# Causal layer's opening: bias tiles of four heads first, the others in the first three steps, and the first stack in two halves

## The chip, the cores and the metric

One Trainium2 chip, one core. The metric is device time in microseconds of one launch; lower is better. The program is one launch that runs eight layers one after the other on activations that stay on chip.

## The reference, cut to what matters

The model is a chain of eight residual layers on x of shape (4, 1024, 128). The change touches the fifth, a causal attention with 16 heads of 8 channels and a relative position bias:

```python
q = heads(x @ Wq + bq); k = heads(x @ Wk + bk); v = heads(x @ Wv + bv)   # heads: (B, 16, T, 8)
q = q * cos + rotate_half(q) * sin
k = k * cos + rotate_half(k) * sin
bias = rel_bias_table[rel_pos_bucket_causal(rel_pos)].transpose(2, 0, 1)  # (16, T, T)
att = (jnp.einsum('bhid,bhjd->bhij', q, k) + bias[None]) * (1.0 / math.sqrt(D))
att = jnp.where(causal[None, None], att, -jnp.inf)
y = jnp.einsum('bhij,bhjd->bhid', jax.nn.softmax(att, axis=-1), v)
return y.transpose(0, 2, 1, 3).reshape(B, T, C) @ Wp + bp
```

The bias depends only on the distance of query and key and is constant from a distance of 128 on, so per head two tiles of 128x128 hold all of it that varies.

## The kernel before, in words

**Steps.** `causal_layer` works in U = 16 steps u: for each of 4 batches, 4 groups of 4 heads (gr = u mod 4). A step has 12 blocks bi of queries and keys. `walk` (L1235) writes out one order of work, and every engine runs `walk` with its own functions, so each engine executes its share of that order strictly in sequence. Before step 0 stands the opening: normalise batch 0 (`turn_x`), project q and k (`project`), split them into three bf16 pieces each and store these to DRAM (`split`), load the stacks of steps 0, 1 and 2 (`stack`), values (`values`), the bias tiles of all four head groups (`turn_bias`, four times), then the row maxima of the first 20 query tiles (`top`, 16 and then 4, called through `maxima`), and between these `lower`, which puts the negated maxima into the stack as three further rows.

**A stack** is the matmul operand of one step: 72 rows of queries and 72 rows of keys (three pieces times three copies times 8 channels) plus 3 rows for the maxima, for 4 heads. `stack(u)` on SyncE (L1430) waits until the pieces are stored, then issues two loads of queries (`c` = the halves of 512 tokens, L1440; 24 rows of DRAM broadcast to 72 partitions) and three loads of keys (L1442; 24 rows each). There are three buffers; `stack(u + 2)` is issued in block 2 of step u from step 1 on.

**Row maxima.** `top(u, t)` (L1628 on TensorE, L1779 on VectorE) multiplies one tile of 128 queries with all its keys and takes the row maximum; the keys of its own and the preceding tile are taken together with the bias `bias_q` (L1792), the far ones without (L1791). Tiles t 0 to 15 are the first 512 queries of the four heads. After 16 tiles `join` and `lower` make the maxima rows: TensorE turns them (L1642), VectorE splits them into three pieces (L1818 to L1823), SyncE writes three rows of 4 KB into the stack (L1447), and `scores(u, 0)` on TensorE waits for that (`mp_loaded`, L1651).

**Scores.** Per block and head TensorE multiplies the stack (L1659); the bias of near blocks is added for even heads by TensorE from three bf16 pieces `bias_kp` (L1663) and for odd heads by VectorE from `bias_kd` (L1805). ScalarE takes the exponential (L1557) into `pt`, and TensorE multiplies with the values (`products`, L1681).

**Bias tiles.** TensorE makes 16 rows of 384 bias values (L1585); SyncE stores them to DRAM (L1452), copies them inside DRAM into the shape [16 heads, 128, 256] with each row shifted by one (`dram_toeplitz`, L1454), and loads that as `bias_q` (L1428, 2 MB). `turn_bias(gr)` transposes eight tiles on TensorE (L1625); ScalarE copies the even heads to bf16 (L1514) and the odd ones to `bias_kd` (L1515); VectorE takes the rest (L1773) into `bias_rest`, which lies in half of `pt`; ScalarE copies that to bf16 (L1517); VectorE takes what is left (L1777). Scores and exponentials of step 0 wait until all four groups are split (`bias_split`, L1556, L1653).

**Queues.** All of this layer's transfers are issued by SyncE, in its own `walk` order, on one DMA queue; a wait on SyncE holds back everything behind it. `load_later_weights` (3 MB for later layers) is issued in `lower(0, 1)`. PSUM slots alternate: `claim(n)` on TensorE waits until the reader of slot n - 2 has freed it. Besides the stacks, the later batches' projections (`project`) and values (`values`) are placed inside steps of the batch before: `project` twice in steps with gr 0 and 1 (blocks 4 and 6), `values` once in steps with gr 2 (block 0).

Of the kernel before, what the change touches and what calls it, by code (L numbers as in the profile page):

```python
# [12 lines left out]
P = 128  # L13
# [1171 lines left out]
def causal_layer(nc, g, wq, bq, wk, bk, wv, bv, wp, bp, table, wq_sw, bq_sw, wk_sw, bk_sw, rope, onehot):  # L1185
# [49 lines left out]
    def walk(turn_x=idle, project=idle, split=idle, values=idle, turn_bias=idle, stack=idle, top=idle, join=idle, lower=idle,  # L1235
# [14 lines left out]
        for gr in range(NG):  # L1250
            turn_bias(gr, n)
            n += 1
# [18 lines left out]
        for u in range(U):  # L1271
            b, gr = u // NG, u % NG
            for bi in range(NB):
# [14 lines left out]
                if bi == 6 and u + 1 < U:  # L1288
                    lower(u + 1, 0, n)
                    n += 1  # L1290
# [31 lines left out]
    with ExitStack() as ctx:  # L1322
# [28 lines left out]
        bias_rest = pt[:, 4:8, :].rearrange("p a (b n) -> p a b n", b=2)  # L1351
# [11 lines left out]
        bias_made, bias_stored, toeplitz_stored, bias_loaded = (s.sem(n) for n in ("bias_made", "bias_stored", "toeplitz_stored", "bias_loaded"))  # L1363
# [9 lines left out]
        stacks_loaded = [s.sem(f"stacks_loaded{k}") for k in range(3)]  # L1373
# [27 lines left out]
        with nc.Block() as block:  # L1401
            @block.sync
            def _(sp):
# [11 lines left out]
                def split(b, side, part):  # L1415
                    made = {0: (0, piece1), 2: (1, piece2), 3: (2, piece3)}
                    if part in made:
                        k, ready = made[part]
                        sp.wait_ge(ready, pieces_made(b, side, len(halves_of(b)) - 1))
                        if side:  # L1420
                            sp.dma_start(dram_pieces[1][b % 2, :, k].rearrange("d h t -> h d t"), piece[:, k, :]).then_inc(pieces_stored[1], 16)
                        else:
                            for c in range(2):
                                sp.dma_start(dram_pieces[0][b % 2, k, :, c].rearrange("d h t -> h d t"),
                                             piece[:, k, c * CHUNK:c * CHUNK + CHUNK]).then_inc(pieces_stored[0], 16)
                    if b == 0 and side == 0 and part == 3:
                        sp.wait_ge(toeplitz_stored, 16)
                        sp.dma_start(bias_q[:], dram_toeplitz.rearrange("h p w -> p h w")).then_inc(bias_loaded, 16)  # L1428

                def stack(u):  # L1430
# [7 lines left out]
                    k_rows = dram_pieces[1][b % 2].rearrange("d c h t -> (d c) h t")[:, heads]  # L1438
                    for c in range(2):
                        sp.dma_start(queries[0:KD, u % 3, c], q_rows[:, c].unsqueeze(1).to_broadcast([NP * D, NP, G4, CHUNK])).then_inc(stacks_loaded[u % 3], 16)  # L1440
# [13 lines left out]
                sp.dma_start(dram_toeplitz, bass.AP(dram_bias.tensor, P - 1, [[384, H], [-1, P], [1, W2]])).then_inc(toeplitz_stored, 16)  # L1454
# [52 lines left out]
            def _(act):  # L1507
                nc.scalar.activation(norm_std[:], g.MV[:, :, 1], ACT.Sqrt, bias=g.eps[:, 0:1]).then_inc(std_ready, 1)

                def turn_bias(gr, n):  # L1510
# [6 lines left out]
                    nc.scalar.activation(bias_kp[:, 1, heads], bias_rest[:, gr], ACT.Copy).then_inc(bias2, 1)  # L1517
# [26 lines left out]
                def scores(u, bi, j0):  # L1544
                    lo, mid, hi = span(*blocks[bi])
                    c0 = blocks[bi][0] * CHUNK
                    for j in range(j0, j0 + 2):
# [7 lines left out]
                        if i == 0:  # L1555
                            act.wait_ge(bias_split, NG)  # L1556
# [19 lines left out]
            def _(pe):  # L1576
# [41 lines left out]
                def turn_bias(gr, n):  # L1618

                    pe.wait_ge(bias_loaded, 16)  # L1620
# [7 lines left out]
                def top(u, t, n):  # L1628
                    j, qt = tile_of(t)
                    if t == 0:  # L1630
                        pe.wait_ge(stacks_loaded[u % 3], (u // 3 + 1) * (2 + NP) * 16)
# [12 lines left out]
                def scores(u, bi, j0):  # L1644
# [7 lines left out]
                    if bi == 0 and j0 == 0:  # L1652
                        pe.wait_ge(bias_split, NG)  # L1653
                        pe.wait_ge(ident_ready, 1)
# [56 lines left out]
            def _(dve):  # L1711
# [57 lines left out]
                def turn_bias(gr, n):  # L1769
# [3 lines left out]
                    nc.vector.tensor_tensor(bias_rest[:, gr], turned[:, 0], bias_kp[:, 0, heads], ALU.subtract).then_inc(bias_rest1, 1)  # L1773
# [3 lines left out]
                    nc.vector.tensor_tensor(bias_kp[:, 2, heads], bias_rest[:, gr], bias_kp[:, 1, heads], ALU.subtract).then_inc(bias_split, 1)  # L1777

                def top(u, t, n):  # L1779
                    j, qt = tile_of(t)  # L1780
                    h = u % NG * G4 + j
                    if t == 0 and u == 0:
# [718 lines left out]
```

## Time and profile before

| | us |
|---|---|
| three runs | 2548.55, 2555.51, 2568.52 |
| median | 2555.51 |
| the profiled execution, its own time | 2549.93 |
| its span, first to last instruction | 2548.2 |
| causal layer's first instructions in that span | 792 |
| first exponential of its step 0 | 852.8 |

The profile is of one execution; the device time exceeds the span by 1.7 us. Times in the rows are from the span's start. "PEld" is TensorE's weight load, PE its matmul, DVE VectorE, ACT ScalarE, POOL GpSimd, SPq the issuing of transfers by SyncE. A row in a timeline may merge consecutive like instructions (x6): its duration then runs from the first to the last.

### The profile page before, as it was taken

Reading aid. Unit: us, or ns where it says so; the run is one execution under the profiler, and the core shown is the slowest. Engines: PE = TensorE matmul, PEld = TensorE weight load, DVE = VectorE, ACT = ScalarE, POOL = GpSimd, SP = SyncE. Lnnn points to the kernel's source line nnn. Section 1 sums busy time; section 2 is a strip of 40 time slices with the busy share of each in tenths; the row PEclk is TensorE's granted clock in tenths of the full one; section 3 lists DMA queues with packets and bytes.
Section 4 is the critical chain, followed back from the end, with each engine's and each line's share of the span. In section 5 each row is a group of like instructions: output and inputs, shape, how many; then the busy total and the mean of one; then the engine's idle time right before and its main releaser. Section 6 shows DMA issues by size and latency. Waiting matters only on the chain. (4 is left out here: it accounts for less than half of the span.)

```text
span 2548.2 us, 70853 instructions
## 1 busy us (share of the span) xinstructions
PE 2142.7 (84%) x26112; PEld 1528.1 (60%) x26112; DVE 1645.6 (65%) x5515; ACT 1436.2 (56%) x3704; POOL 1190.5 (47%) x1203
## 2 busy tenths in 40 slices
PE   6589957679983699899898977948999999999696
PEld 3289954369982234434343435937787888788396
DVE  6733347653325688888788854357888888888532
ACT  5455554255553255555455655537777777777353
POOL 2156654136655030120110002648988888888264
PEclk8689988879995699999999997969999999999798
DMA  4011120001115311121111001123433334333113
GB/s 137 34 40 44 45 89 4 34 24 45 45 40 184 101 45 39 33 51 25 47 33 39 21 2 52 45 82 95 115 106 107 109 108 111 105 110 106 43 43 94
DMA packets 99673, 167.45 MB, mean 66 GB/s; under 512 B 22345, under 2 KB 40456, under 8 KB 98056
## 3 DMA queue, kind: packets, MB, share of 16 engines
q1 hardware_dynamic: 85760, 135.11, 18.5%
q0 software_dynamic: 13568, 27.81, 3.7%
q8 instruction: 216, 3.54, 0.6%
q14 instruction: 121, 0.99, 0.1%
q10 hardware_dynamic: 8, 0.00, 0.0%
HBM read 65.19 MB, written 32.79 MB: 38 GB/s over the span
## 5 line engine op out<-in xcount | busy, mean ns | idle before, releaser
L1557 ACT ACTIVATE ca_pt<-ca_ps 128x512 f32<-128x512 f32 (+3 forms) x768 | 342.5, 492 | 295.8 <-PE ca_ps L1663 120.7
L734 PE MATMUL ffn_ps<-ffn_xst,ffn_up_w 128*128 128x128 f32 x3392 | 421.0, 278 | 0.2 <-issue 0.2
L734 PEld LDWEIGHTS ffn_ps<-ffn_xst,ffn_up_w 128*128 128x128 f32 x3392 | 403.2, 195 | 1.2 <-issue 1.2
L857 DVE TENSOR_TENSOR ffn_hid<-ffn_sg,ffn_ps 128x512 f32<-128x512 f32 x212 | 145.9, 688 | 374.7 <-PE ffn_ps L734 133.7
L576 POOL DMA_INDIRECT ffn_xs<-ffn_x,ffn_token_at x212 | 205.9, 971 | 311.0 <-DVE ffn_token_at L840 166.1
L581 POOL DMA_INDIRECT ffn_y<-ffn_ys,ffn_result_at x212 | 209.4, 988 | 114.7 <-DVE ffn_ys L863 67.7
L1636 PE MATMUL ca_ps<-ca_stacks 72*128 72x512 bf16 (+3 forms) x768 | 215.2, 342 | 52.1 <-DVE ca_m_near L1792 34.4
L643 ACT ACTIVATE ffn_sg<-ffn_ps 128x512 f32<-128x512 f32 x212 | 125.7, 593 | 233.3 <-remote 191.3
L1659 PE MATMUL ca_ps<-ca_stacks 75*128 75x512 bf16 (+3 forms) x768 | 244.6, 334 | 8.4 <-ACT ca_pt L1557 4.5
L1791 DVE TENSOR_REDUCE ca_m_far<-ca_ps 128x1 f32<-128x128 f32 (+5 forms) x384 | 236.8, 617 | 22.1 <-PE ca_ps L1636 19.6
L1792 DVE CUSTOM_DVE_ANT_0 ca_spill<-ca_ps,ca_bias_q 128x256 f32<-128x256 f32 (+1 forms) x512 | 200.7, 397 | 11.6 <-PE ca_ps L1636 10.4
L1481 POOL TENSOR_TENSOR ca_full<-ca_rot 128x512 f32<-128x512 f32 x12 | 15.3, 1277 | 380.8 <-DVEq L1745 380.8
L2049 POOL TENSOR_TENSOR im_el<-im_ee,im_rr 128x512 f32<-128x512 f32 x128 | 163.4, 1276 | 15.6 <-ACT im_ee L2089 12.1
L742 PE MATMUL ffn_ps<-w_w,ffn_hid 128*128 x1136 | 157.0, 281 | 15.9 <-DVE ffn_ys L863 12.7
L1636 PEld LDWEIGHTS ca_ps<-ca_stacks 72*128 72x128 bf16 x768 | 68.2, 99 | 170.1 <-DVE ca_m_near L1792 105.9
L2043 POOL TENSOR_TENSOR im_rope_qk<-im_t,im_mates 128x512 f32<-128x512 f32 x128 | 164.1, 1282 | 8.0 <-DMA im_mates<-im_t 6.5
L2028 POOL TENSOR_TENSOR im_pt_e<-im_pt,im_own_g 128x512 f32<-128x512 f32 x128 | 162.8, 1272 | 5.4 <-DVE im_pt L2298 5.4
L1681 PE MATMUL ca_ps<-ca_pt,ca_vp 128*9 128x512 f32 (+3 forms) x1536 | 161.9, 493 | 0.0
L2096 ACT ACTIVATE im_pe_<-im_s,im_nm 128x32 f32<-128x32 f32 x512 | 157.0, 315 | 0.0
L650 ACT ACTIVATE ffn_up_w<-w_w 128x1024 f32 x142 | 150.4, 1060 | 11.1 <-DVE ffn_table_e L829 3.6
L742 PEld LDWEIGHTS ffn_ps<-w_w,ffn_hid 128*128 128x128 f32 x1136 | 137.9, 191 | 27.9 <-issue 25.9
L1659 PEld LDWEIGHTS ca_ps<-ca_stacks 75*128 75x128 bf16 x768 | 74.7, 98 | 117.9 <-ACT ca_pt L1557 72.6
(343 smaller groups left out, 4742.7 us busy)
## 6 DMA issues: line engine op xcount, KB each, us to landing
im_mates<-im_t SPq DMA_DIRECT2D x256, 128.0 KB, 2.0
im_mem_by<-im_mem SPq DMA_DIRECT2D x248, 130.0 KB
ffn_got<-ffn_y SPq DMA_DIRECT2D x48, 256.0 KB, 5.8
ca_stacks<-scratch_q_piece SPq DMA_DIRECT2D x32, 288.0 KB
ca_stacks<-scratch_k_piece SPq DMA_DIRECT2D x48, 192.0 KB
ffn_x<-ffn_xn SPq DMA_DIRECT2D x32, 256.0 KB, 2.0
w_w<-in_L_ffn_experts_w_dram SPq DMA_DIRECT2D x2, 2048.0 KB, 11.8
ffn_xs<-ffn_x,ffn_token_at POOLq DMA_INDIRECT x212
```

The lines of the kernel that those rows point to most:

```text
L576: nc.gpsimd.indirect_dma_start(out=xs[:, n % XS, :], out_offset=None, in_=xn_rows[:, :], in_offset=bass.IndirectOffsetOnAxis(ap=token_at[: ...
L581: nc.gpsimd.indirect_dma_start(out=y_rows[:, :], out_offset=bass.IndirectOffsetOnAxis(ap=result_at[:, n:n + 1], axis=0), in_=ys[:, n % YS, ...
L734: last = nc.tensor.matmul(ps[:, bank, j * P:j * P + P], up_w[:, n % WS, first + j * P:first + j * P + P], xst[:, n % 2, :], start=True, st ...
L742: last = nc.tensor.matmul(ps[:, 5, 0:P], hid[:, n % 2, j * P:j * P + P], down(e, j), start=(j == 0), stop=(j == IB - 1))
L1557: nc.scalar.activation(pt[:, i % 8, lo - c0:hi - c0], ps[:, tile_bank(i), lo - c0:hi - c0], ACT.Exp, scale=SCALE).then_inc(p_ready, 1)
L1636: last = nc.tensor.matmul(slot_row(n)[:, c:e], queries[0:KD, u % 3, qt // CT, j, qt % CT * P:qt % CT * P + P], stacks[0:KD, u % 3, 1, j, c ...
L1659: last = nc.tensor.matmul(ps[:, tile_bank(i), lo - c0:hi - c0], stacks[:, u % 3, 1, j, kt * P:kt * P + P], queries[:, u % 3, q4, j, lo - c ...
L1791: nc.vector.tensor_reduce(m_far[:, u % 2, t:t + 1], slot_row(n)[:, 0:lo], AX_X, ALU.max)
L1792: nc.vector.tensor_tensor_reduce(spill[:, n % 2, 0:hi - lo], slot_row(n)[:, lo:hi], bias_q[:, h, W2 - (hi - lo):W2], 1.0, NEG, ALU.add, AL ...
L2028: nc.gpsimd.tensor_tensor(pt_e[:, j % 2], pt[:].unsqueeze(2).to_broadcast(shape), own_g[:, j % NQ], ALU.mult).then_inc(S["pte_ready"], 1)
L2043: nc.gpsimd.tensor_tensor(rope_qk[:, k % 2].rearrange("p a b -> p (a b)"), t1[:], mates[:, k % 2, :], ALU.subtract).then_inc(S["rope_ready ...
L2049: nc.gpsimd.tensor_tensor(el[:, k % 3].rearrange("p a b -> p (a b)"), ee[:], rr[:], ALU.add).then_inc(S["el_ready"], 1)
```

## The change

The shifted copy, the load of `bias_q` and `turn_bias` are each cut in two. For heads 0 to 3 they stay in the opening: the copy and, after a wait for it, the load are issued before SyncE enters `walk`. For heads 4 to 15 the copy is issued at the end of `stack(0)`, its wait and the load at the beginning of `stack(2)`, and `turn_bias(1)`, `(2)` and `(3)` run in block 8 of steps 0, 1 and 2. `stack(0)` is loaded in two halves of 512 tokens (queries and keys), each with its own semaphore; `top(0, 0)` waits for the first half, `top(0, 16)` for the second. `bias_rest` becomes a buffer of its own for one group. Exponentials and scores of step u wait for the first u + 1 groups.

```diff
         values(0, n)
         n += 1
-        for gr in range(NG):
-            turn_bias(gr, n)
-            n += 1
+        turn_bias(0, n)
+        n += 1
...
                 if bi == 6 and u + 1 < U:
                     lower(u + 1, 0, n)
                     n += 1
+                if bi == 8 and u + 1 < NG:
+                    turn_bias(u + 1, n)
+                    n += 1
                 maxima(quota // 3)
...
-        bias_rest = pt[:, 4:8, :].rearrange("p a (b n) -> p a b n", b=2)
+        bias_rest = s.sb("bias_rest", [P, 2, W2])
...
-                    if b == 0 and side == 0 and part == 3:
-                        sp.wait_ge(toeplitz_stored, 16)
-                        sp.dma_start(bias_q[:], dram_toeplitz.rearrange("h p w -> p h w")).then_inc(bias_loaded, 16)
...
+                    if u == 0:
+                        for c, loaded_half in ((0, first_loaded), (1, stacks_loaded[0])):
+                            sp.dma_start(queries[0:KD, 0, c], q_rows[:, c].unsqueeze(1).to_broadcast([NP * D, NP, G4, CHUNK])).then_inc(loaded_half, 16)
+                            for a in range(NP):
+                                cols = slice(c * CHUNK, c * CHUNK + CHUNK)
+                                sp.dma_start(stacks[a * NP * D:(a + 1) * NP * D, 0, 1, :, cols], k_rows[:, :, cols]).then_inc(loaded_half, 16)
+                        sp.dma_start(dram_toeplitz[G4:H], bass.AP(dram_bias.tensor, G4 * 384 + P - 1, [[384, H - G4], [-1, P], [1, W2]])).then_inc(toeplitz_stored, 16)
+                        return
+                    if u == 2:
+                        sp.wait_ge(toeplitz_stored, 32)
+                        sp.dma_start(bias_q[:, G4:H], dram_toeplitz[G4:H].rearrange("h p w -> p h w")).then_inc(later_bias_loaded, 16)
...
                 sp.wait_ge(bias_stored, 16)
-                sp.dma_start(dram_toeplitz, bass.AP(dram_bias.tensor, P - 1, [[384, H], [-1, P], [1, W2]])).then_inc(toeplitz_stored, 16)
+                sp.dma_start(dram_toeplitz[0:G4], bass.AP(dram_bias.tensor, P - 1, [[384, G4], [-1, P], [1, W2]])).then_inc(toeplitz_stored, 16)
+                sp.wait_ge(toeplitz_stored, 16)
+                sp.dma_start(bias_q[:, 0:G4], dram_toeplitz[0:G4].rearrange("h p w -> p h w")).then_inc(bias_loaded, 16)
                 sp.wait_ge(filled, 6)
                 walk(split=split, stack=stack, lower=lower)
...
                         if i == 0:
-                            act.wait_ge(bias_split, NG)
+                            act.wait_ge(bias_split, 1)
...
                 def turn_bias(gr, n):
-                    pe.wait_ge(bias_loaded, 16)
+                    pe.wait_ge(later_bias_loaded if gr else bias_loaded, 16)
...
-                    if t == 0:
-                        pe.wait_ge(stacks_loaded[u % 3], (u // 3 + 1) * (2 + NP) * 16)
+                    if u == 0 and t == 0:
+                        pe.wait_ge(first_loaded, (1 + NP) * 16)
+                    elif t == (0 if u else HALF):
+                        pe.wait_ge(stacks_loaded[u % 3], (u // 3 + 1) * (2 + NP) * 16 - (16 if u % 3 == 0 else 0))
...
                     if bi == 0 and j0 == 0:
-                        pe.wait_ge(bias_split, NG)
+                        pe.wait_ge(bias_split, min(u + 1, NG))
...
                     dve.wait_ge(bias_copied, 2 * gr + 2)
+                    if gr:
+                        dve.wait_ge(bias_split, gr)
...
+                    if t == 0 and u == 1:
+                        dve.wait_ge(later_bias_loaded, 16)
```

## Rows read from the trace of the kernel before

**Rows 1.** Timeline, SyncE's transfers around the opening: start, duration, engine, line, tiles, count

```profile
802.38 0.64 SPq L1454 DMA_DIRECT2D scratch_toeplitz<-scratch_bias  x1
809.60 3.79 SPq L1424 DMA_DIRECT2D scratch_q_piece<-ca_piece  x6
813.43 0.60 SPq L1428 DMA_DIRECT2D ca_bias_q<-scratch_toeplitz  x1
816.61 2.79 SPq L1421 DMA_DIRECT2D scratch_k_piece<-ca_piece  x3
824.75 1.74 SPq L1440 DMA_DIRECT2D ca_stacks<-scratch_q_piece  x2
826.53 1.35 SPq L1442 DMA_DIRECT2D ca_stacks<-scratch_k_piece  x3
...
848.46 1.87 SPq L1447 DMA_DIRECT2D ca_stacks<-ca_m_piece  x3
```

**Rows 2.** Timeline, TensorE and VectorE at the end of the opening (in brackets: idle before, releaser)

```profile
836.41 0.13 PEld L1636 LDWEIGHTS ca_ps<-ca_stacks 72*128 72x128 bf16 x2 [6.37 <-DMA ca_stacks<-scratch_k_piece]
...
848.15 0.28 DVE L1823 TENSOR_TENSOR ca_m_piece<-ca_m_rest,ca_m_piece 16x128 bf16<-16x128 f32 x1
...
851.52 0.10 PEld L1659 LDWEIGHTS ca_ps<-ca_stacks 75*128 75x128 bf16 x1 [1.16 <-issue]
```

**Rows 3.** Transfers by line: count, KB each, us from issue to landing

```profile
scratch_toeplitz<-scratch_bias SPq DMA_DIRECT2D x1, 2048.0 KB, 10.0
ca_bias_q<-scratch_toeplitz SPq DMA_DIRECT2D x1, 2048.0 KB, 9.4
```

**Rows 4.** Transfers of the pieces: all q stores, all k stores, the opening's last k store

```profile
DMA to landing us min/median/max: 2.3/2.4/2.7
...
DMA to landing us min/median/max: 2.8/2.9/6.4
...
scratch_k_piece<-ca_piece SPq DMA_DIRECT2D x1, 256.0 KB, 5.8
```

**Rows 5.** Windows: length, busy us (count) by engine, clock, DMA share, GB/s

```profile
804.00:811.00 7.00, 7.00 (x14) 2.40 (x12) 6.16 (x10) 2.52 (x4) 3.73 (x3) 0.87 0.96 289
816.00:823.00 7.00, 0.65 (x5) 0.46 (x5) 2.79 (x5) 2.73 (x5) 3.81 (x3) 0.74 1.05 355
826.00:836.00 10.00, 2.60 (x19) 1.83 (x17) 5.81 (x8) 6.20 (x11) 4.18 (x4) 0.84 0.68 157
836.00:847.00 11.00, 6.55 (x18) 1.86 (x19) 7.97 (x41) 0.52 (x1) 0.00 (x0) 0.50 0.77 171
```

**Rows 6.** SyncE's waits: us in total, times, longest

```profile
SPq L1454 <- DMA scratch_bias<-ca_pt: 3.9, 1, 3.9
```

**Rows 7.** Bias tiles of a group: timeline (TensorE, then two rows of the tile view, ns)

```profile
826.86 1.07 PE L1625 MATMUL ca_ps<-g_ident,ca_bias_q 128*128 128x128 f32 x8 [0.40 <-DVEq L1775]
...
L1514 ACT ACTIVATE ca_bias_kp<-ca_ps x4: 579/579/597, 824.8 to 832.0; 128x512 bf16<-128x512 f32 x4
L1773 DVE TENSOR_TENSOR ca_pt<-ca_ps,ca_bias_kp x4: 678/692/692, 826.0 to 833.1; 128x512 f32<-128x512 f32 x4
```

**Rows 8.** Window of blocks 7 to 11 of step 1, columns as in rows 5

```profile
943.00:958.00 15.00, 15.00 (x121) 6.87 (x120) 14.11 (x43) 10.09 (x23) 14.63 (x14) 1.00 0.20 54
```

**Rows 9.** Timeline of ScalarE, like places of steps 1 and 2

```profile
914.64 0.60 ACT L1557 ACTIVATE ca_pt<-ca_ps 128x512 f32<-128x512 f32 x1 [0.49 <-DVE ca_ps L1805]
...
927.06 0.64 ACT L1565 ACTIVATE ca_ysb<-ca_ps 128x512 f32<-128x512 f32 x1
...
941.56 0.60 ACT L1557 ACTIVATE ca_pt<-ca_ps 128x512 f32<-128x512 f32 x1 [4.41 <-PE ca_ps L1663]
...
957.84 0.60 ACT L1557 ACTIVATE ca_pt<-ca_ps 128x512 f32<-128x512 f32 x1 [0.49 <-DVE ca_ps L1805]
...
972.39 0.64 ACT L1565 ACTIVATE ca_ysb<-ca_ps 128x512 f32<-128x512 f32 x1
...
980.39 0.60 ACT L1557 ACTIVATE ca_pt<-ca_ps 128x512 f32<-128x512 f32 x1 [1.96 <-PE ca_ps L1663]
```

More of the change, by code:

```diff
@@ L1362, in causal_layer @@
         brows_loaded, brows_turned, bcols_ready = s.sem("brows_loaded"), s.sem("brows_turned"), s.sem("bcols_ready")
-        bias_made, bias_stored, toeplitz_stored, bias_loaded = (s.sem(n) for n in ("bias_made", "bias_stored", "toeplitz_stored", "bias_loaded"))
+        bias_made, bias_stored, toeplitz_stored, bias_loaded, later_bias_loaded = (s.sem(n) for n in ("bias_made", "bias_stored", "toeplitz_stored", "bias_loaded", "later_bias_loaded"))
         bias_copied, bias_rest1, bias2, bias_split, ident_ready = (s.sem(n) for n in ("bias_copied", "bias_rest1", "bias2", "bias_split", "ident_ready"))
@@ L1372, in causal_layer @@
         pieces_stored = [s.sem("q_pieces_stored"), s.sem("k_pieces_stored")]
-        stacks_loaded = [s.sem(f"stacks_loaded{k}") for k in range(3)]
+        stacks_loaded, first_loaded = [s.sem(f"stacks_loaded{k}") for k in range(3)], s.sem("first_loaded")
         vp_ready = s.sem("vp_ready")
@@ L1516, in turn_bias @@
                     act.wait_ge(bias_rest1, gr + 1)
-                    nc.scalar.activation(bias_kp[:, 1, heads], bias_rest[:, gr], ACT.Copy).then_inc(bias2, 1)
+                    nc.scalar.activation(bias_kp[:, 1, heads], bias_rest[:], ACT.Copy).then_inc(bias2, 1)
                 def turn_x(b, n):
@@ L1772, in turn_bias @@
                     dve.wait_ge(bias_copied, 2 * gr + 2)
-                    nc.vector.tensor_tensor(bias_rest[:, gr], turned[:, 0], bias_kp[:, 0, heads], ALU.subtract).then_inc(bias_rest1, 1)
+                    if gr:
+                        dve.wait_ge(bias_split, gr)
+                    nc.vector.tensor_tensor(bias_rest[:], turned[:, 0], bias_kp[:, 0, heads], ALU.subtract).then_inc(bias_rest1, 1)
                     dve.wait_ge(bias_rest1, gr + 1)
@@ L1776, in turn_bias @@
                     dve.wait_ge(bias2, gr + 1)
-                    nc.vector.tensor_tensor(bias_kp[:, 2, heads], bias_rest[:, gr], bias_kp[:, 1, heads], ALU.subtract).then_inc(bias_split, 1)
+                    nc.vector.tensor_tensor(bias_kp[:, 2, heads], bias_rest[:], bias_kp[:, 1, heads], ALU.subtract).then_inc(bias_split, 1)
                 def top(u, t, n):
```

## The prediction

> **What bounds the kernel now.** The change sits in the opening of the causal layer, so I read four views of that stretch alone: SyncE's queue in order of time, the engines' timeline at the end of the opening, the landing times of the transfers, and windows of DMA use. The reader should see in them that the opening is a chain of transfers. The last k pieces are issued by 819.4 (816.61 + 2.79), but `stack(0)` starts only at 824.75 [rows 1], since the last k store took 5.8 us where 2.9 is the median of all k stores [rows 4]: it stands behind the 2 MB load of `bias_q`, issued at 813.43 and landed 9.4 us later, at 822.8 [rows 1, 3]. Then TensorE waits for the whole first stack: its first `top` starts at 836.41, after 6.37 us of idleness that a stack load ended [rows 2]. From there 12.0 us of row maxima and splitting lead to 848.43 (848.15 + 0.28), SyncE writes the maxima rows at 848.46, and the scores of step 0 begin at 851.52 [rows 1, 2]. All later steps follow that moment in each engine's fixed order. So the opening's worth is the start of the scores, 851.5, and what else counts is what is added to steps 0 to 2.
>
> **The change part by part.** All sums are against the profiled execution (2549.93).
>
> *1. The narrow copy.* The copy inside DRAM for 16 heads is issued at 802.38 and lands after 10.0 us, at 812.4 [rows 1, 3]. SyncE now waits for the copy of 4 heads, and behind that wait stand the q stores, which began at 809.60, and everything after them. No row shows a copy of 4 heads. Scaled by bytes, with 2.0 us that do not shrink (q stores of 128 KB land in 2.4 [rows 4]), it lands after 2.0 + 8.0/4 = 4.0 us, at 806.4, and costs nothing. At the other end it takes as long as the whole, 10.0. I take the upper end, for a reason in the windows: the 16-head copy and the 128-row load of `bias_q` ran at DMA shares of 0.96 and 1.05, the stack loads, whose DRAM side has 24 rows, at 0.68 and 0.77 [rows 5]. A transfer with an awkward number of rows leaves a part of the engines idle; one of 4 heads would leave more, and if each head keeps to one engine the copy is exactly as slow as that of 16.
> The Trainium skill, "DMA: Bandwidth & Descriptors", section "Why a DMA increments its semaphore by 16 and not by 1", has a rule for this: a transfer uses the largest number of engines up to 16 that divides the outermost dimension of both sides. By it 24 rows use 12 engines, a share of 0.75, and the trace agrees (0.68, 0.77 [rows 5]); 4 heads would use 4, which no run here shows yet, and the sum would keep the upper end.
> So SyncE reaches the q stores at about 812.4 plus 0.6 for the load of `bias_q`, 813.0 instead of 809.6. Six issues of 0.63 and a landing of 2.5 then end near 818.7, 3.3 later than before; ScalarE's k pieces wait for that, and the k stores are issued 3.3 later. But the big load no longer stands in front of them: the last one lands 2.9 after its issue at 822.2, at 825.1. `stack(0)` starts +0.4 against 824.75. With the lower end it would start at 818.9 + 2.9 = 821.8, that is -2.9.
>
> *2. Half a stack first.* The first stack landed 11.6 us after its first issue (824.75 to 836.4 [rows 1, 2]). With 1.9 us until data flow, half the bytes take 1.9 + 9.7/2 = 6.7 us: 825.1 + 6.7 = 831.8, so the first `top` starts 4.6 us earlier. The bias work of group 0 (about 4 us, part 4) follows the values on TensorE and ScalarE and is hidden by the wait for the stack; without that cover it would cost its 4 us. The pieces of the maxima are ready at 848.4 - 4.6 = 843.8, and TensorE reaches the scores at 846.9.
>
> *3. What SyncE and its queue do meanwhile.* `stack(0)` is now 8 issues (2 x 0.87 + 6 x 0.45 = 4.4 us by [rows 1]), to 829.5; then the copy of 12 heads (0.6) and `stack(1)` (3.1) to about 833.2. Then SyncE waits for the copy of 12 heads. Data flow in this order: stack 0, copy, stack 1, `bias_q`, stack 2. The three stacks moved between 826 and 847 in the trace, at 157 and 171 GB/s [rows 5]: 7.0 us each. The copy of 12 heads takes 8.0 us by part 1's reasoning (one head per engine; 6.0 by bytes), so from 827.0 it ends at 827.0 + 7.0 + 8.0 = 842.0 and is seen at about 842.5. SyncE then issues `bias_q` (0.6) and stack 2 (3.1), and only at 846.2 the maxima rows, which take it 1.87 us, to 848.1. That wait alone costs 2.4 us of the 4.6 gained (846.2 against 843.8).
> Then the maxima rows stand in the queue behind stack 1 (7.0), `bias_q` (1.5 MB at the 355 GB/s of [rows 5], 4.4) and stack 2 (7.0): 842.0 + 18.4 = 860.4, and with some 0.8 us to be seen 861.2. That a small transfer waits for large ones ahead of it, I read from two places: the k store above, and the 24 KB store of the bias rows, which SyncE awaited for 3.9 us [rows 6] behind a 1 MB load, against 2.4 for a 128 KB store [rows 4]. Scores would start at 861.2 instead of 851.5: +9.7. Bounds: if the maxima rows overtake what is queued, they land 1.2 us after their issue as before (850.3 to 851.5), at 849.3, or -2.2; with the narrow copy at its lower end as well, everything is 3.3 earlier, -5.5; if the copy and the stacks also slow each other by a tenth (3.3 of the 33 us from 827 to 860), +13.
> The same page, section "Two DMAs through the same engine are not ordered", says that descriptors start in the queue's order on each engine though they may complete otherwise; with it the sum is the same as by the rows, and it is the reason why the overtaking gets a small chance.
>
> *4. Bias tiles inside the steps.* Three times TensorE transposes eight tiles (1.07 us), ScalarE makes three copies of about 0.6 and VectorE two subtractions of 0.69 [rows 7]. Before, all four groups lay under the wait for the stack (they ended before 836.4); in the steps they do not. In blocks 7 to 11 VectorE is busy for 14.11 of 15.00 us and TensorE for all of it [rows 8], and here a chain of five stages runs between engines that each work in order: 1.07 + 1.2 + 0.69 + 0.63 + 0.69 = 4.3 us if nothing covers it. The queues behind the waits are the row maxima and bias additions on VectorE and the exponentials on ScalarE, for which TensorE's next tiles wait. Nearest rows: step 2 has `values` inserted in block 0, and takes 972.39 - 957.84 = 14.55 to the same copy where step 1 took 927.06 - 914.64 = 12.42, so 2.1 for an insertion; step 1 has two projections in blocks 4 and 6 and takes 14.50 (927.06 to 941.56) where step 2 takes 8.00 (972.39 to 980.39), so 3.25 for each [rows 9]. Bounds per group: 0 (covered by slack) and 4.3. I take the mean of the two insertions, 2.7, and 3 x 2.7 = +8.1.
> Other edits (own buffer for `bias_rest`, waits for fewer groups, a wait of VectorE for the later tiles at the first `top` of step 1) cost nothing: the tiles stand ahead of stack 2 and of the maxima rows in the queue, so they land before the scores start.
>
> *Sum:* +9.7 + 8.1 = +17.8, 2549.93 + 17.8 = 2567.7 for an execution like the profiled one. The median of the three runs shown is 5.6 higher, so for a median I predict 2573, 0.7% above 2555.51.
>
> **Rivals.**
> *The opening's gain survives* (not slower): the narrow copy scales with its bytes, the maxima rows are not held by the queue, and the three groups hide in the steps. Scores start at 846.0, -5.5, and bias costs nothing: 2544.4, as a median 2550. For it: ScalarE still finds 4.41 us of idleness in one place of step 1 [rows 9]. Against it: the shares in [rows 5], the k store behind `bias_q`. It decides at the landing of the maxima rows: before 849 the change wins. Chance 0.17.
> *The wait takes the place of the one removed:* the narrow copy is as slow as the wide one, SyncE hangs on the copy of 12 heads, but the rows overtake stack 2. Opening -2.2, bias +8.1: +5.9, as a median 2561.4. Chance 0.20.
> *Everything queues and nothing covers:* opening +13, bias 3 x 4.3 = +12.9: +25.9, as a median 2581.4. For it: VectorE at 94% where the groups land. Chance 0.13.
> My forecast: 0.50.
>
> **How the numbers follow.** The likeliest gives 2573. Runs of the same kernel spread over 20 us here, and about 1% (25 us) is what a measurement of this kernel can tell from no change. The range reaches from the surviving gain (2550) to the case above with some scatter, 2587; the likeliest case alone spans 2562 to 2582. Faster by over 1% (below 2530) is outside every case: 0.02. Slower by over 1% (above 2581) is most of the last rival and the upper tail of the forecast: 0.18. Within 1%: 0.80.
>
> **What would show it.** Right: the q stores begin near 813 instead of 809.6; `stack(0)` starts near 825; the first `top` near 832; SyncE idle for some 8 us before `stack(2)`; the maxima rows issued near 846 and TensorE idle for 10 us or more before the first L1659, near 861; steps 0 to 2 longer by 2 to 4 us each around block 8. Wrong: q stores still at 809.6 (the narrow copy is quick), or L1659 starting within 3 us of the last early `top` (no queueing), or blocks 8 and 9 no longer than before.

## The result, and the profile after

The changed kernel takes 2573.95 us (median of 15 runs, 2565.95 to 2580.93) against 2557.92 (15 runs, 2545.84 to 2568.52): ratio 1.0062, 95% interval 1.0045 to 1.0079, so slower by some 16 us. Its profiled span is 2566.8 against 2548.2, +18.6. Nearly all of it, 17.9, is there by the third group of bias tiles, so what the other layers add is small; when the causal layer adds its last result to the residual it is 17.1 late (745.12 after its first transfer against 727.99). The mean granted clock of TensorE is 0.912 against 0.916; a part of the loss is a fall of that clock, shown below.

SyncE's timeline of the changed kernel around the opening (start, duration, engine, line, tiles, count):

```profile
802.12 0.76 SPq L1464 DMA_DIRECT2D scratch_toeplitz<-scratch_bias  x1
810.18 0.40 SPq L1466 DMA_DIRECT2D ca_bias_q<-scratch_toeplitz  x1
810.70 3.90 SPq L1426 DMA_DIRECT2D scratch_q_piece<-ca_piece  x6
817.62 2.78 SPq L1423 DMA_DIRECT2D scratch_k_piece<-ca_piece  x3
822.76 0.85 SPq L1440 DMA_DIRECT2D ca_stacks<-scratch_q_piece  x1
...
827.33 0.76 SPq L1444 DMA_DIRECT2D scratch_toeplitz<-scratch_bias  x1
828.19 4.83 SPq L1450 DMA_DIRECT2D ca_stacks<-scratch_q_piece  x2
833.07 1.35 SPq L1452 DMA_DIRECT2D ca_stacks<-scratch_k_piece  x3
837.76 0.40 SPq L1448 DMA_DIRECT2D ca_bias_q<-scratch_toeplitz  x1
838.20 3.02 SPq L1450 DMA_DIRECT2D ca_stacks<-scratch_q_piece  x2
841.26 2.00 SPq L1452 DMA_DIRECT2D ca_stacks<-scratch_k_piece  x3
843.30 2.46 SPq L1457 DMA_DIRECT2D ca_stacks<-ca_m_piece  x3
```

The engines' timeline at the end of the opening (in brackets the idleness before, and what ended it):

```profile
829.63 0.13 PEld L1649 LDWEIGHTS ca_ps<-ca_stacks 72*128 72x128 bf16 x2 [14.11 <-DMA ca_stacks<-scratch_k_piece]
...
841.37 0.28 DVE L1840 TENSOR_TENSOR ca_m_piece<-ca_m_rest,ca_m_piece 16x128 bf16<-16x128 f32 x1
...
857.09 0.10 PEld L1672 LDWEIGHTS ca_ps<-ca_stacks 75*128 75x128 bf16 x1 [13.50 <-issue]
```

Windows of the changed kernel, during the copy of 4 heads and during TensorE's idleness (length; busy time of PE, PEld, DVE, ACT, POOL; granted clock; DMA share; GB/s):

```profile
804.00:810.00 6.00, 5.79 (x13) 2.03 (x12) 5.83 (x9) 2.19 (x4) 3.83 (x3) 1.00 0.24 83
846.00:857.00 11.00, 0.00 (x0) 0.00 (x0) 0.00 (x0) 0.00 (x0) 0.00 (x0) 0.50 0.68 171
```

Read in order. The gain is there at first: `stack(0)` starts at 822.76 against 824.75, the first `top` at 829.63 against 836.41, and the maxima are ready at 841.65 (841.37 + 0.28) against 848.43 [rows 1, 2]: 6.8 us earlier. Then SyncE, which had hung on the copy of 12 heads until 837.76, writes the maxima rows only at 843.30, and these take until 857.09 to reach TensorE, where before it was 848.46 to 851.52, 3.1 us [rows 1, 2]. The second window is the picture of this: for 11 us no engine works at all, while the transfers move at 171 GB/s. The 6.8 us gained have become 5.6 us lost.

ScalarE's timeline at like places of the steps, of the changed kernel:

```profile
923.42 0.60 ACT L1569 ACTIVATE ca_pt<-ca_ps 128x512 f32<-128x512 f32 x1 [0.49 <-DVE ca_ps L1822]
...
936.19 0.65 ACT L1577 ACTIVATE ca_ysb<-ca_ps 128x512 f32<-128x512 f32 x1
...
985.47 0.65 ACT L1577 ACTIVATE ca_ysb<-ca_ps 128x512 f32<-128x512 f32 x1
...
1015.24 0.59 ACT L1577 ACTIVATE ca_ysb<-ca_ps 128x512 f32<-128x512 f32 x1
```

and the last of these places in the kernel before:

```profile
997.36 0.59 ACT L1565 ACTIVATE ca_ysb<-ca_ps 128x512 f32<-128x512 f32 x1
```

Against [rows 9] the first three are late by 8.78, 9.13 and 13.08 us, and the last, by the row of before above, by 17.88. One group of bias tiles lies ahead of the first place, a second between the second and the third, the third ahead of the last. Before the first group the steps were late by 5.13 (the first copy of the products, 888.50 against 883.37). So the groups cost 3.7, 4.0 and 4.8, and another 0.35 lies between the first two places. From the scores, which start 5.57 late, to the last place that makes 17.88 - 5.57 = 12.3.

The timeline of block 8 of step 0 in the changed kernel shows what a group does:

```profile
909.29 1.09 PE L1636 MATMUL ca_ps<-g_ident,ca_bias_q 128*128 128x128 f32 x8
...
909.74 0.08 DVE L1809 DVE_READ_ACCUMULATOR2_ANT ca_m_near<- 128x1 f32 x1
...
910.42 0.60 ACT L1526 ACTIVATE ca_bias_kp<-ca_ps 128x512 bf16<-128x512 f32 x1 [0.77 <-PE ca_ps L1636]
...
910.92 0.59 ACT L1527 ACTIVATE ca_bias_kd<-ca_ps 128x512 f32<-128x512 f32 x1
...
911.54 0.69 DVE L1788 TENSOR_TENSOR ca_bias_rest<-ca_ps,ca_bias_kp 128x512 f32<-128x512 f32 x1 [1.72 <-ACT ca_bias_kd L1527]
...
912.27 0.63 ACT L1529 ACTIVATE ca_bias_kp<-ca_bias_rest 128x512 bf16<-128x512 f32 x1 [0.76 <-DVE ca_bias_rest L1788]
...
912.35 0.55 PE L1649 MATMUL ca_ps<-ca_stacks 72*128 72x512 bf16 x2 [0.97 <-DVEq L1790]
...
912.93 0.69 DVE L1792 TENSOR_TENSOR ca_bias_kp<-ca_bias_rest,ca_bias_kp 128x512 bf16<-128x512 f32 x1 [0.69 <-ACT ca_bias_kp L1529]
```

VectorE ends its row maxima at 909.82 and its second subtraction at 913.62. In these 3.80 us it does nothing but the two subtractions (1.38); the rest, 1.72 + 0.70, it stands still for ScalarE's copies, though its next row maxima are queued right behind. It was busy 94% of this kind of stretch [rows 8], so what it loses is not made up.

Behind the third group something comes on top. The timeline shows the eight products of one block just ahead of that group and just behind it, and the window shows the stretch behind it (columns as in the windows above):

```profile
998.54 1.05 PE L1694 MATMUL ca_ps<-ca_pt,ca_vp 128*9 128x512 f32 x8
...
1005.46 1.90 PE L1694 MATMUL ca_ps<-ca_pt,ca_vp 128*9 128x512 f32 x8
```

```profile
1005.24:1008.65 3.41, 3.41 (x15) 1.01 (x15) 2.57 (x8) 1.58 (x4) 0.00 (x0) 0.50 0.00 0
```

TensorE's granted clock is at its lower level (0.50, 1.2 GHz) there, and the same work takes 1.90 us instead of 1.05. In the kernel before, the products at the second of these places (at 989.00) take 1.04. Ahead of the fall TensorE had waited 0.97 us for VectorE inside the group and 0.95 us behind it; in the first two groups it waits as long and the clock stays at 1.00, so these waits alone do not explain the fall.

### The profile page after: what moved, and what is told of

Read it like the earlier page. It is cut to its first block and busy times, and to the rows that moved or that the text cites. A ratio compares the mean times of both kernels' runs of the same rounds, so it can differ in the third digit from the quotient of the medians.

```text
span 2566.8 us, 70863 instructions
## 1 busy us (share of the span) xinstructions
PE 2142.9 (83%) x26112; PEld 1525.6 (59%) x26112; DVE 1649.6 (64%) x5515; ACT 1435.1 (56%) x3704; POOL 1188.4 (46%) x1203
## 5 line engine op out<-in xcount | busy, mean ns | idle before, releaser
L1808 DVE TENSOR_REDUCE ca_m_far<-ca_ps 128x1 f32<-128x128 f32 (+5 forms) x384 | 236.8, 617 | 20.8 <-PE ca_ps L1649 18.3
L2066 POOL TENSOR_TENSOR im_el<-im_ee,im_rr 128x512 f32<-128x512 f32 x128 | 163.2, 1275 | 13.7 <-ACT im_ee L2106 10.6
L2060 POOL TENSOR_TENSOR im_rope_qk<-im_t,im_mates 128x512 f32<-128x512 f32 x128 | 164.1, 1282 | 10.6 <-DMA im_mates<-im_t 8.9
```

What stands on the lines that cost most here:

```text
L1808: nc.vector.tensor_reduce(m_far[:, u % 2, t:t + 1], slot_row(n)[:, 0:lo], AX_X, ALU.max)
L2060: nc.gpsimd.tensor_tensor(rope_qk[:, k % 2].rearrange("p a b -> p (a b)"), t1[:], mates[:, k % 2, :], ALU.subtract).then_inc(S["rope_ready ...
L2066: nc.gpsimd.tensor_tensor(el[:, k % 3].rearrange("p a b -> p (a b)"), ee[:], rr[:], ALU.add).then_inc(S["el_ready"], 1)
```

## Experiments

Two theories. Mine: the opening is lost because SyncE holds the maxima rows back and they then queue behind stack 1, the 1.5 MB of bias and stack 2; the narrow copy is slow for its size; and the groups cost time in the steps because of VectorE. The rivals: the narrow copy or its cut scales by bytes, the bias tiles in the steps are the whole loss, or a place with less VectorE work makes them cheap.

Each run is compared with the kernel before on its own chip (the chip of runs 1, 2, 3 and 6 has it at 2556.78, that of runs 4, 5, 7 and 8 at 2572.44, so ratios count). The stretches are of one profiled execution of each kernel. Since the layers ahead of this one shift a little from run to run, they are counted in each profile from the layer's first transfer, the load of the bias table (792.13 before, 792.24 after), and the first `top` and the scores are the starts of their first matmuls. The last two columns hold the stretch from the scores of step 0 to ScalarE's ninth copy of the products, the first of step 4, when all groups are done, and what both stretches together differ by from before.

| kernel | first `top` | maxima rows issued | scores of step 0 | scores to ninth copy | both, against before | ratio of the whole, 95% |
|---|---|---|---|---|---|---|
| before | 44.29 | 56.33 | 59.42 | 198.05 | | |
| the change | 37.40 | 51.06 | 64.88 | 210.37 | +17.8 | 1.0062 [1.0045, 1.0079] |
| 1, one copy | 39.98 | 52.01 | 62.57 | 211.03 | +16.1 | 1.0071 [1.0045, 1.0097] |
| 2, rows ahead of stack 2 | 38.35 | 50.37 | 53.60 | 210.25 | +6.4 | 1.0016 [0.9999, 1.0033] |
| 3, tiles in the opening | 37.77 | 51.92 | 65.50 | 196.37 | +4.4 | 1.0020 [0.9993, 1.0046] |
| 4, queue mended | 36.80 | 48.83 | 51.91 | 212.91 | +7.4 | 0.9997 [0.9979, 1.0015] |
| 5, tiles by GpSimd | 36.38 | 48.42 | 51.50 | 201.51 | -4.5 | 0.9969 [0.9949, 0.9989] |
| 6, halves alone | 40.02 | 54.63 | 57.72 | 198.04 | -1.7 | 1.0003 [0.9979, 1.0027] |
| 7, floor | 36.02 | 50.14 | 53.21 | 197.34 | -6.9 | 0.9958 [0.9941, 0.9975] |
| 8, tiles in block 3 | 35.83 | 47.87 | 50.94 | 210.86 | +4.3 | 1.0016 [0.9999, 1.0033] |

**1. The shifted copy in one piece again**

```diff
-sp.dma_start(dram_toeplitz[0:G4], bass.AP(dram_bias.tensor, P - 1, [[384, G4], [-1, P], [1, W2]])).then_inc(toeplitz_stored, 16)
+sp.dma_start(dram_toeplitz, bass.AP(dram_bias.tensor, P - 1, [[384, H], [-1, P], [1, W2]])).then_inc(toeplitz_stored, 16)
...
-sp.dma_start(dram_toeplitz[G4:H], bass.AP(dram_bias.tensor, G4 * 384 + P - 1, [[384, H - G4], [-1, P], [1, W2]])).then_inc(toeplitz_stored, 16)
...
-sp.wait_ge(toeplitz_stored, 32)
```

> The changed kernel, but the copy inside DRAM is made for all 16 heads at the start, in the place of the copy of 4 heads, and there is no second copy; the load of bias_q for heads 4 to 15 stays in stack(2). Theory (a copy keeps to as many engines as it has heads, so each engine carries one head either way): SyncE waits 8.5 to 10 us for 2 MB where it waited 8.0 for 0.5 MB, the q stores begin at 811 to 812.5 (810.7 with the change), the queue loses the copy of 12 heads (about 5 us), the maxima rows are issued as soon as they are ready, and the scores of step 0 start near 853 instead of 857.1. Steps 0 to 2 as with the change. Total 3 to 5 us below the changed kernel. Rival (a copy takes time by its bytes, and 8.0 us for 0.5 MB has another reason): four times the bytes take over 20 us, q stores after 820, total 5 us or more above the changed kernel.

Its SyncE timeline:

```profile
802.91 0.64 SPq L1462 DMA_DIRECT2D scratch_toeplitz<-scratch_bias  x1
813.01 0.40 SPq L1464 DMA_DIRECT2D ca_bias_q<-scratch_toeplitz  x1
...
833.74 5.25 SPq L1448 DMA_DIRECT2D ca_stacks<-scratch_q_piece  x1
```

Four times the bytes take 813.01 - 802.91 = 10.1 us where the copy of 4 heads took 8.06. A quarter of the copy costs four fifths of the time, so the narrow copy is slow for its size. Without the copy of 12 heads the maxima rows are issued as soon as they are ready (12.03 after the first `top`, as before), but the scores still come 10.6 us after: the queue alone holds them, and the scores are only 2.3 us earlier than with the change, where I had expected some 4. The total is not to be told from the change's, where I had expected 3 to 5 us less.

**2. Stack 2 and its bias load behind the maxima rows**

```diff
-        for u in range(3):
+        for u in range(2):
             stack(u)
...
         lower(0, 0, n)
+        stack(2)
```

> The changed kernel, but SyncE issues stack(2), with its wait for the second copy and the load of the later bias tiles, behind the maxima rows of step 0 instead of ahead of them. Theory (the rows wait in the queue behind what was issued before them): only stack 1 is ahead of them, they land near 846 and the scores of step 0 start at 845 to 848 instead of 857.1, 9 to 12 us below the changed kernel in total. Rival (the rows were late because SyncE was held, and the queue does not matter): only the 1.65 us between ready (841.65) and issued (843.30) are gained, scores near 855.5.

Its timeline, SyncE and then TensorE:

```profile
845.30 1.87 SPq L1458 DMA_DIRECT2D ca_stacks<-ca_m_piece  x3
...
848.50 0.10 PEld L1673 LDWEIGHTS ca_ps<-ca_stacks 75*128 75x128 bf16 x1 [1.29 <-issue]
```

From issue to scores 3.2 us, as in the kernel before, where the change takes 13.8. One moved call brings the scores 11.3 us forward (1.65 of it is SyncE's hold, which goes too) and leaves the steps as they are in the change (210.25). So the opening's loss was the order of the queue, and what remains is the groups in the steps.

**3. All tiles in the opening, the queue as in the change**

```diff
-        turn_bias(0, n)
-        n += 1
+        for gr in range(NG):
+            turn_bias(gr, n)
+            n += 1
...
-                if bi == 8 and u + 1 < NG:
-                    turn_bias(u + 1, n)
-                    n += 1
...
-last = nc.tensor.transpose(slot_row(n)[:, c:c + P], bias_q[:, gr * G4 + j, r * P:r * P + P], g.ident[:])
+last = nc.tensor.transpose(slot_row(n)[:, c:c + P], bias_q[:, j, r * P:r * P + P], g.ident[:])
```

> The changed kernel, but turn_bias runs four times in the opening, as before the change; since only the tiles of heads 0 to 3 are there by then, all four groups are made from them (the values of heads 4 to 15 are left out, the work is the same). Transfers as in the change. Theory (12.8 us of the loss is the three groups inside steps 0 to 2): the scores of step 0 start within 1 us of 857.1, since the groups hide under the waits for the stack and the maxima rows; steps 0 to 2 have their lengths of before, total 11 to 14 us below the changed kernel, 4 to 7 above the kernel before. Rival (the steps are longer because of late tiles or because PSUM slots alternate otherwise): steps 0 to 2 stay 8 us or more longer than before.

The scores are as late as with the change (65.50 against 64.88), and the steps are as quick as before (196.37 against 198.05). This kernel makes all tiles from those of heads 0 to 3 and so leaves out the values of heads 4 to 15; the work is the same. The two losses are thus separate: taking either away leaves the other.

**6. The half stack alone, in the kernel before**

```diff
+                    if u == 0:
+                        for c, loaded_half in ((0, first_loaded), (1, stacks_loaded[0])):
+                            sp.dma_start(queries[0:KD, 0, c], q_rows[:, c].unsqueeze(1).to_broadcast([NP * D, NP, G4, CHUNK])).then_inc(loaded_half, 16)
...
+                        return
...
-                    if t == 0:
-                        pe.wait_ge(stacks_loaded[u % 3], (u // 3 + 1) * (2 + NP) * 16)
+                    if u == 0 and t == 0:
+                        pe.wait_ge(first_loaded, (1 + NP) * 16)
```

> The kernel before, with one part of the change alone: the first stack loaded in two halves. Theory (in the kernel before the bias tiles hide under the wait for the stack, and end only 1.3 us before it): the first half lands near 831.5, but VectorE is at the bias tiles until 835.2, so the row maxima start 1 to 2 us earlier and the total falls by 1 to 2 us, not measurable. Rival (the half load would give its 4.6 to 5 us by itself): scores of step 0 near 847.

The first `top` comes 4.3 us earlier, but the scores only 1.7. Between `top` and the maxima rows it takes 14.6 us, not 12.0. The timeline of this run shows why:

```profile
827.02 0.23 PE L1645 MATMUL ca_ps<-ca_stacks 72*128 72x128 bf16 x1 [1.83 <-DMA ca_stacks<-scratch_k_piece]
...
829.46 0.69 DVE L1786 TENSOR_TENSOR ca_bias_kp<-ca_pt,ca_bias_kp 128x512 bf16<-128x512 f32 x1 [0.69 <-ACT ca_bias_kp L1524]
...
830.07 0.28 DVE L1801 CUSTOM_DVE_ANT_0 ca_spill<-ca_ps,ca_bias_q 128x128 f32<-128x128 f32 x1
```

TensorE has the first tile at 827, but VectorE is still splitting the fourth group and takes the first maximum at 830.07. The wait for the stack had hidden four groups; a wait that is shorter by 4.3 us hides them no more. So leaving groups out of the opening is worth 2.6 us there. The whole run is not to be told from before.

**4. Mended queue: one copy that the q stores do not wait for, bias of 4 heads behind the q stores, stack 2 behind the maxima rows**

```diff
+                    if b == 0 and side == 0 and part == 3:
+                        sp.wait_ge(toeplitz_stored, 16)
+                        sp.dma_start(bias_q[:, 0:G4], dram_toeplitz[0:G4].rearrange("h p w -> p h w")).then_inc(bias_loaded, 16)
...
-                sp.dma_start(dram_toeplitz[0:G4], bass.AP(dram_bias.tensor, P - 1, [[384, G4], [-1, P], [1, W2]])).then_inc(toeplitz_stored, 16)
-                sp.wait_ge(toeplitz_stored, 16)
-                sp.dma_start(bias_q[:, 0:G4], dram_toeplitz[0:G4].rearrange("h p w -> p h w")).then_inc(bias_loaded, 16)
+                sp.dma_start(dram_toeplitz, bass.AP(dram_bias.tensor, P - 1, [[384, H], [-1, P], [1, W2]])).then_inc(toeplitz_stored, 16)
```

(and the edits of run 2, and of run 1 at the other two places)

> The changed kernel with its transfers put in another order: one copy of all 16 heads at the start, as before the change; the load of heads 0 to 3 behind the q stores, so that SyncE waits for nothing ahead of them; the load of heads 4 to 15 and stack(2) behind the maxima rows of step 0. Theory (the opening is the chain of q stores, k stores, half a stack, row maxima, and the rows' landing): counted from the layer's first transfer, the q stores begin near 17.5 us (18.5 with the change), stack(0) near 30, the first top near 37, the scores of step 0 near 52.5 (59.4 before, 64.9 with the change); the three groups still cost 12 to 14 us in the steps; total 5 to 7 us above the kernel before. Rival (the groups in the steps cost what they do because of the late opening): they cost less than 8 us here, total at or below the kernel before.

The opening now keeps its gain: scores at 51.91, 7.5 earlier than before and 13.0 earlier than with the change. The steps lose it again, with 14.9 more than before. By the profile that leaves +7.4; by the runs it is the same as before (-0.8 us, with some 4.6 to either side), under the 5 to 7 above before that I had expected. The two don't meet; the gap is some 4 us beyond the interval. A part of it is again the clock. This run's window right behind the first group reads

```profile
913.95:920.78 6.83, 6.19 (x29) 1.98 (x30) 5.29 (x16) 2.56 (x7) 0.00 (x0) 0.50 0.11 32
```

where the change stays at 1.00, and the first group costs 6.1 here (37.84 between the first two copies of the products against 31.76 before) and 3.7 in the change. Without these 2.4 the gap is some 1 us. Besides, the profiled execution of the kernel before (2549.93) is shorter than all of its 35 runs on this chip (2559.80 and more). How often the clock falls at that place, one profile can't tell.

**5. The same, with the splitting of groups 1 to 3 done by GpSimd**

```diff
+                def split_bias(gr):
+                    heads = slice(gr * G4 // 2, gr * G4 // 2 + G4 // 2)
+                    pool.wait_ge(bias_copied, 2 + 3 * gr)
+                    nc.gpsimd.tensor_tensor(bias_rest[:], bias_rest[:], bias_kp[:, 0, heads], ALU.subtract).then_inc(bias_rest1, 1)
+                    pool.wait_ge(bias_rest1, gr + 1)
+                    nc.gpsimd.tensor_copy(bias_kp[:, 1, heads], bias_rest[:]).then_inc(bias2, 1)
+                    pool.wait_ge(bias2, gr + 1)
+                    nc.gpsimd.tensor_tensor(bias_kp[:, 2, heads], bias_rest[:], bias_kp[:, 1, heads], ALU.subtract).then_inc(bias_split, 1)
...
+                    if gr:
+                        act.wait_ge(bias_split, gr)
+                        nc.scalar.activation(bias_rest[:], turned[:, 0], ACT.Copy).then_inc(bias_copied, 1)
```

> The order of transfers of e4, and for groups 1 to 3 the two subtractions and the second bf16 copy are done by GpSimd from a copy in SBUF that ScalarE makes; VectorE has no part in them and nobody waits for a round trip. TensorE and ScalarE keep their work (1.07 us and three copies). Theory (a group costs about 4 us because VectorE, nearly full there, waits for ScalarE and back within it): a group costs 1 to 2.5 us, total 3 us above to 3 below the kernel before, and the best version so far. Rival (the cost is TensorE's transposes and ScalarE's copies): a group still costs 3.5 us or more, total as e4.

Block 8 of step 0 in its timeline:

```profile
905.10 1.09 PE L1656 MATMUL ca_ps<-g_ident,ca_bias_q 128*128 128x128 f32 x8
...
907.21 0.61 ACT L1544 ACTIVATE ca_bias_rest<-ca_ps 128x512 f32<-128x512 f32 x1
...
907.91 0.55 PE L1669 MATMUL ca_ps<-ca_stacks 72*128 72x512 bf16 x2 [0.73 <-ACTq L1546]
...
908.26 1.15 POOL L1508 TENSOR_TENSOR ca_bias_rest<-ca_bias_rest,ca_bias_kp 128x512 f32<-128x512 f32 x1
...
909.48 0.61 POOL L1510 CAST ca_bias_kp<-ca_bias_rest 128x512 bf16<-128x512 f32 x1
...
910.17 1.16 POOL L1512 TENSOR_TENSOR ca_bias_kp<-ca_bias_rest,ca_bias_kp 128x512 bf16<-128x512 f32 x1
```

The chain is longer than in the change, from 905.10 to 911.33 against 909.29 to 913.62, but VectorE is out of it. ScalarE takes the values out of PSUM in one more copy, so TensorE's next slot is free at 907.9. That is 1.7 us after the transposes end, where the change takes 2.0 (909.29 + 1.09 to 912.35), so an earlier slot explains at most 0.3 us of a group. Against run 7 below, which has the same queue and no tiles in the steps, the groups cost 1.5, 1.7 and 1.75 (by the copies of the products) and 4.2 in the table; against before it is 3.5, where the change has 12.3. Behind none of the groups does the granted clock fall, so what the falls cost is saved here too. By its ratio it is the fastest kernel here that does the whole work: 0.31% under before, 0.51 to 0.11 by the interval, and by the two ratios (0.9969 / 1.0062) 0.9% under the change.

**7. The floor: mended queue, and all tiles in the opening**

(the edits of runs 3 and 4 together)

> The order of transfers of e4 with turn_bias four times in the opening, all from the tiles of heads 0 to 3 (the values of heads 4 to 15 are left out, the work is the same). It shows what the opening alone gives. Theory: the three further groups take 2.4 us each behind group 0, end 1 to 2 us after the half stack has landed and so delay the first top by that; the scores start near 54, and steps 0 to 2 are as before: total 5 to 7 us below the kernel before. Rival (an earlier opening is given back in step 0, where TensorE runs at its lower clock for longer): total within 2 us of the kernel before.

Scores at 53.21, steps as before (197.34), together -6.9 and by the runs -0.42%, some 11 us (6 to 15 by the interval), where I had expected 5 to 7. This kernel, too, leaves out the values of heads 4 to 15. It isn't quite a floor: with four groups in the opening the maxima rows come 14.1 us after the first `top` (50.14 - 36.02), in runs 4, 5 and 8 with one group 12.0.

**8. Mended queue, the tiles in block 3 instead of block 8**

```diff
-                if bi == 8 and u + 1 < NG:
+                if bi == 3 and u + 1 < NG:
```

> e4 with the three groups in block 3 of steps 0 to 2 instead of block 8. Theory (the cost is a chain of five stages between engines that are nearly full; where ScalarE and VectorE have idle time the same chain costs less): 2 to 4 us for a group, total 2 to 6 us below e4. Rival (the chain costs its length wherever it stands): total as e4 within 1 us.

My theory that the groups cost less in a place earlier in the step is not borne out: the steps take 12.8 us more than before, as in the change, and by the runs the kernel is no faster than run 4 (2572.60 against 2569.90). In block 3 of step 0 the profile has:

```profile
881.09 0.69 DVE L1789 TENSOR_TENSOR ca_bias_rest<-ca_ps,ca_bias_kp 128x512 f32<-128x512 f32 x1 [2.12 <-ACT ca_bias_kd L1528]
...
882.48 0.69 DVE L1793 TENSOR_TENSOR ca_bias_kp<-ca_bias_rest,ca_bias_kp 128x512 bf16<-128x512 f32 x1 [0.70 <-ACT ca_bias_kp L1530]
```

It is the same chain: VectorE stands still for 2.12 and 0.70 us and works 1.38, 4.2 in all. So VectorE waits in the middle of the chain in either block. What block 3 itself costs stays open: the first group adds 2.4 here (34.22 from the scores to the first copy of the products against 31.82 before), and at the second and the third the granted clock falls to 0.50 for 6.83 us each (932.21 to 939.04, 983.40 to 990.23).

## Why it went as it did, step by step

1. **The narrow copy: right reason, wrong size.** I took the upper bound, 10.0 us; it took 8.06. So `stack(0)` started 2.0 us early instead of 0.4 late. The reason held: the copy ran at a DMA share of 0.24, where that of 16 heads had 0.96 [rows 5]. The rule in the Trainium skill, "DMA: Bandwidth & Descriptors", section "Why a DMA increments its semaphore by 16 and not by 1", gives 4 of 16 engines for 4 heads, a share of 0.25, and the trace agrees (0.24, 83 GB/s). What I had not allowed for is that 4 engines working alone are a little quicker each than 16 together: 83 GB/s for 4 against 289 for 16 [rows 5] is 20.8 against 18.1 for one, if 4 engines moved it. By that estimate the 10.0 us would be 8.7, so it would account for 1.3 of the 2.0 us.

2. **The half stack: as predicted.** 822.76 to 829.63 is 6.9 us, predicted 6.7. Group 0 was hidden by the wait, as said; run 6 shows what happens to four.

3. **SyncE's hold and the queue: right mechanism, too long.** Predicted: rows issued at 846.2, 2.4 after the maxima are ready, and 15.0 until the scores. Measured: 843.30, 1.65 after, and 13.8 until the scores. The wait on the copy of 12 heads was 3.3 us, where I wrote that SyncE would idle for some 8 (by my own sum 9.3, from 833.2 to 842.5): stack 1's two query loads alone took SyncE 4.83 us to issue, against 1.74 for stack 0's before [rows 1], so part of the time went there, and the copy landed earlier (10.4 us after its issue; I had 13.0, from 829.5 to 842.5). Run 2 shows that the order is the cause. So the term "opening" came to +5.6, not +9.7; of the difference, 4.1, step 1 makes 2.2 (by the maxima's readiness, 841.65 against the forecast 843.8), the hold 0.75 and the queue 1.2.

4. **The groups in the steps: the term that was mis-sized.** Predicted 2.7 each, +8.1; measured 3.7, 4.0 and 4.8, and 12.3 from the scores on. I had the chain's 4.3 as the upper bound and did not take it, because I averaged two insertions of the kernel before, `values` and `project` [rows 9]. Those are handed from TensorE to another engine and done; nothing comes back to VectorE in their midst. And their mean was itself a little high, for the first of the two projections ran at the lower clock (0.50 from 928.68 to 932.09), as TensorE's timeline of the kernel before shows:

```profile
928.17 3.24 PE L1600 MATMUL ca_ps<-ca_xt,ca_w 128*128 128x512 f32 x4 [0.35 <-DVE ca_m_near L1792]
...
939.18 1.96 PE L1600 MATMUL ca_ps<-ca_xt,ca_w 128*128 128x512 f32 x4 [0.29 <-DVEq L67]
```

The row that mattered was VectorE's 14.11 of 15.00 [rows 8]: an engine with 6% of slack that stops twice per group loses nearly all of the chain. Run 5 takes VectorE out of it and gets 3.5 for three groups. The third group's 4.8 is over my upper bound; VectorE loses 3.80 us around that group too (1000.04 to 1003.84), and 0.85 of the other 1.0 is what the products behind it lose at the lower clock (1.90 against 1.05). My sum had no term for the clock; why it falls there is open.

The sum, +17.8, met the 17.9 of this layer's first steps because the opening's error of -4.1 and the groups' of +4.2 cancelled. The total bears out neither term's size; only the stretches do.

The rivals: the gain does not survive, since the maxima rows take 13.8 us and not 3.1, though run 4 shows that it would reach 7.5 in another order. The rows do not overtake what is queued, by the same number. The third rival, that nothing covers the groups, was nearer the truth for the steps (4.3 each) than my forecast was, while its +13 for the opening was not reached.

## What to carry to other kernels

When a transfer is moved, write out what will stand ahead of the next small, urgent one on that queue: here one call behind the maxima rows was worth 11 us. A chain that goes out from a full engine and comes back to it costs that engine nearly the chain's length; judge it by the engine's slack in that stretch and not by insertions that don't return, and give it to an engine that nobody waits for, even where it runs longer there. When a stretch costs more than its chain, look at the granted clock in it, and in the row that the price was taken from. A shorter wait also hides less: look at what lay under it before counting it as gained.

## What the hardware showed that I had not expected

- A copy in DRAM of four rows of heads and a quarter of the bytes took 8.06 us, and the whole took 10.1: 83 GB/s against 280 to 289.
- Issuing is not free when much is queued: the same pair of query loads took SyncE 1.74 us before [rows 1], 4.83 us in the changed kernel, right behind the copy of 12 heads, and one of them alone 5.25 us in run 1. The issue stood still; the profile doesn't say what it stood for.
- From shortly after the first copy of the products in step 0 TensorE's granted clock is 1.00 in all profiles, but in some it falls again to its lower level (0.50, 1.2 GHz) for 3.41 or 6.83 us, at places that differ: behind the third group in the change and in runs 1, 2 and 4, in run 4 behind the first group too, in run 8 at the second and the third. The kernel before has one such fall at the projection shown above, and so have the change and runs 1 and 2, so the groups are not the only occasion. In runs 3, 5, 6 and 7, where VectorE splits no tiles in the steps, the clock stays at 1.00 for 159 us or more. With one profile of each kernel, the cause is not shown.
- It also falls in the causal layer's last step in some of the profiles. In run 6 the window at that place reads

```profile
1491.00:1497.00 6.00, 5.63 (x20) 0.85 (x22) 0.00 (x0) 4.40 (x10) 0.00 (x0) 0.50 0.00 1
```

and in the kernel before

```profile
1496.00:1502.00 6.00, 5.05 (x30) 1.31 (x30) 0.01 (x1) 5.21 (x11) 0.00 (x0) 1.00 0.01 4
```

From the third-last copy of the products to the last addition to the residual it took 40.05 us in the one and 33.8 in the other. Six microseconds are as much as the effects sought here, so the ends of layers in single profiles can't be compared; the stretches of the table end before that, though they hold the falls named above.
